# Decoder layer with 4-bit FFN weights: spilled tiles asked for earlier, scaled identity on ScalarE, products by halves of columns

**Profile.** The page is one execution under the profiler, slowest core; times in us unless marked ns, Lnnn a source line. Parts: engine busy times, 40 slices in busy tenths (PEclk is TensorE's granted clock), DMA queues, the critical chain, the costliest instruction groups (busy, mean ns, idle before and its releaser), DMA issues. The chain is left out here.

```text
span 421.8 us, 4427 instructions; the slowest of 8 cores (412.5 to 421.8 us)
## 1 busy us (share of the span) xinstructions
PE 339.3 (80%) x1270; PEld 194.8 (46%) x1270; DVE 300.1 (71%) x385; ACT 312.8 (74%) x341; POOL 261.1 (62%) x152
## 2 busy tenths in 40 slices
PE   3999999799999468666678249999799985827992
PEld 1446545788888236444433114444344433403441
DVE  0266959995666288999985789978769768587304
ACT  1554757876999565876898467999999999999200
POOL 2133673766888255655367255998887989789500
PEclk9999999989999858896989786999899999976998
DMA  7999995799996499631279116775863505569001
GB/s 201 292 328 297 311 312 165 184 291 329 338 345 210 92 326 335 219 99 51 46 237 338 79 56 183 213 249 178 284 214 99 163 7 183 187 240 332 12 0 50
DMA packets 27160, 85.13 MB, mean 202 GB/s; under 512 B 4032, under 2 KB 5440, under 8 KB 27072
## 3 DMA queue, kind: packets, MB, share of 16 engines
q1 hardware_dynamic: 27136, 84.85, 63.7%
HBM read 74.35 MB, written 7.86 MB: 195 GB/s over the span
## 5 line engine op out<-in xcount | busy, mean ns | idle before, releaser
L271 POOL TENSOR_TENSOR ring<-ring,scale_rows 128x1024 f32<-128x1024 f32 x66 | 172.2, 2609 | 93.8 <-DVE ring L251 92.7
L251 DVE TENSOR_TENSOR ring<-term_b,sum 128x1024 f32<-128x1024 f32 x66 | 80.7, 1222 | 37.2 <-ACT term_b L192 35.1
L192 ACT ACTIVATE bent<-code,slope_bias 128x1024 f32<-128x1024 int32 x66 | 75.4, 1142 | 29.6 <-DMA code<-in_codes 29.5
L242 DVE SCALAR_TENSOR_TENSOR sum<-term_a,sum 128x1024 f32<-128x1024 f32 x66 | 80.4, 1218 | 16.1 <-ACT term_a L192 15.0
L259 POOL TENSOR_SCALAR sum<-code 128x1024 f32<-128x1024 int32 x66 | 74.0, 1122 | 18.6 <-DMA code<-in_codes 13.3
L192 ACT ACTIVATE term_a<-bent,slope_bias 128x1024 f32<-128x1024 f32 x66 | 73.0, 1106 | 10.4 <-DVE sum L242 10.4
L192 ACT ACTIVATE bent<-bent,slope_bias 128x1024 f32<-128x1024 f32 x66 | 75.2, 1139 | 0.0
L1032 PE MATMUL gu<-ring,x2T 128*128 128x512 f32 (+1 forms) x160 | 66.9, 572 | 8.3 <-POOL ring L271 7.4
L192 ACT ACTIVATE term_b<-clamp_a,slope_bias 128x1024 f32<-128x1024 f32 x66 | 72.9, 1105 | 0.5 <-DVE ring L251 0.4
L228 DVE TENSOR_SCALAR clamp_a<-code 128x1024 f32<-128x1024 int32 x66 | 58.5, 886 | 20.8 <-DMA code<-in_codes 20.8
L431 PE MATMUL qkv_acc<-x_all,w_qkv_slots 128*128 128x512 f32 x128 | 58.1, 615 | 7.5 <-DMA x_all<-in_xT 6.9
(11 more groups left out here) (121 smaller groups left out, 332.5 us busy)
## 6 DMA issues: line engine op xcount, KB each, us to landing
code<-in_codes SPq DMA_DIRECT2D x66, 512.0 KB, 6.3
w_qkv_slots<-in_w_qkv SPq DMA_DIRECT2D x24, 512.0 KB, 10.4
spill<-ring SPq DMA_DIRECT2D x14, 512.0 KB, 10.0
late<-spill SPq DMA_DIRECT2D x14, 512.0 KB, 7.4
ctx_raw<-in_ctx SPq DMA_DIRECT2D x8, 512.0 KB, 5.6
wo_slots<-in_w_o SPq DMA_DIRECT2D x6, 512.0 KB, 9.2
scale_rows<-in_scales SPq DMA_DIRECT2D x5, 512.0 KB, 4.6
scale_rows<-in_scales SPq DMA_DIRECT2D x10, 256.0 KB, 6.9
```

Source lines behind the costliest of these rows:

```text
L192: self.nc.scalar.activation(out, src, ACT.Prelu, bias=self.bias[:, j:j + 1], scale=scale, alpha=alpha).then_inc(done, 1)
L242: self.nc.vector.scalar_tensor_tensor(out=total, in0=self.term_a[:], scalar=OFFSET, in1=total, op0=ALU.add, op1=ALU.add).then_inc(self.a_a ...
L251: self.nc.vector.tensor_tensor(self.ring[:, slot_of(p)], self.term_b[:], total, ALU.add).then_inc(self.b_added, 1)
L271: self.nc.gpsimd.tensor_tensor(slot, slot, rows, ALU.mult).then_inc(self.weight_ready, 1)
```

**Starting point.**

| what | us |
|---|---|
| time, median of 3 runs (lowest, highest) | 426.87 (425.34, 427.42) |
| profiled execution: time, span of its slowest core | 423.58, 421.8 |
| spans of the eight cores | 412.5 to 421.8 |
| busy: TensorE, VectorE, ScalarE, GpSimd | 339.3, 300.1, 312.8, 261.1 |
| chain of waits: y_first or gu L1060, one column half of one tile (two instructions) | 0.86 |
| chain of waits: last product ends at | 414.35 |
| chain of waits: end | 418.7 |

**Computes.**

```python
x = layernorm(x + attention(x, Wq, Wk, Wv, Wo))       # 16 heads, rotary, causal, S = 512
x = layernorm(x + matmul(fake_quant(x), fake_quant(ctx_4096)))   # 8-bit grid, K = 1024
def ffn(x):                                            # DFF = 2752, R = 16
    Wg, Wu, Wd = (NF4[codes] * absmax for g, u, d)     # blocks of 64, codes are int32
    h = relu(x @ Wg.T + x @ ga @ gb) * (x @ Wu.T + x @ ua @ ub)
    return h @ Wd.T + h @ da @ db
return layernorm(x + ffn(x))
```

**Patch.** One tile fewer is spilled, and one fewer is made beside the projections, so the FFN phase makes 33 tiles. Tiles 7 to 12 are asked for among the loads of codes. ScalarE makes the scaled identity, and VectorE takes the reciprocal ahead of the mask of the next head. The last five eighths of the output projection, the quantized product, and the last three tiles of the last FFN product go by column halves: all of the first half, then all of the second.

```diff
-SPILL = 14
+SPILL = 13
-A_TILES = 21
+A_TILES = 20
...
-            def project(p):
+            def project(p, halves=(0, 1)):
                 pe.wait_ge(out_copied, p + 1)
                 pe.wait_ge(wo_landed[p % WO], 16 * (p // WO + 1))
-                for n in range(2):
+                for n in halves:
                     last = nc.tensor.matmul(acc[:, n], oT[:, p], wo[p % WO][:, n * BANK:(n + 1) * BANK],
                                             start=p == 0, stop=p == PAIRS - 1)
-                last.then_inc(o_done, 1)
+                if 1 in halves:
+                    last.then_inc(o_done, 1)
+                elif p == PAIRS - 1:
+                    last.then_inc(o_first_done, 1)
...
-            for p in range(PAIRS):
+            for p in range(PAIRS - WO):
                 project(p)
+            for n in range(2):
+                for p in range(PAIRS - WO, PAIRS):
+                    project(p, halves=(n,))
...
-            for kt in range(KT):
-                pe.wait_ge(q_copied, kt // (KT // 2) + 1)
-                for n in range(2):
+            for n in range(2):
+                for kt in range(KT):
+                    if n == 0 and kt % (KT // 2) == 0:
+                        pe.wait_ge(q_copied, kt // (KT // 2) + 1)
                     last = nc.tensor.matmul(acc[:, n], q1T[:, kt], ctx_q[:, kt, n * BANK:(n + 1) * BANK],
                                             start=kt == 0, stop=kt == KT - 1)
-                    if kt == KT - 1:
-                        last.then_inc(acc_done, 1)
+                last.then_inc(acc_done, 1)
...
                 for stage in stages_at(i):
                     deq.term(act, stage)
+                h = i - 1
+                if 0 <= h < HEADS:
+                    act.wait_ge(inv_done, h + 1)
+                    wait(act, turned_done, h - SPREADS + 1)
+                    nc.scalar.activation(spread[:, h % SPREADS], ident[:], ACT.Copy, scale=row_sum[:, h:h + 1]
+                                         ).then_inc(spread_done, 1)
...
+                h = i - 1
+                if 0 <= h < HEADS:
+                    dve.wait_ge(exp_done, h + 1)
+                    nc.vector.reciprocal(row_sum[:, h:h + 1], row_sum[:, h:h + 1]).then_inc(inv_done, 1)
                 if i < HEADS:
                     dve.wait_ge(score_done, i + 1)
                     nc.vector.tensor_tensor_reduce(...)
-                h = i - 1
-                if 0 <= h < HEADS:
-                    dve.wait_ge(exp_done, h + 1)
-                    nc.vector.reciprocal(row_sum[:, h:h + 1], row_sum[:, h:h + 1]).then_inc(inv_done, 1)
-                    wait(dve, turned_done, h - SPREADS + 1)
-                    dve.wait_ge(inv_done, h + 1)
-                    nc.vector.tensor_scalar(spread[:, h % SPREADS], ident[:], row_sum[:, h:h + 1], None, ALU.mult
-                                            ).then_inc(spread_done, 1)
...
-            dve.wait_ge(o_done, PAIRS)
             for n in range(2):
+                dve.wait_ge(*((o_done, PAIRS) if n else (o_first_done, 1)))
                 nc.vector.tensor_tensor(half(x1, n), half(x1, n), acc[:, n], ALU.add).then_inc(x_added, 1)
...
+            between = {SPILL + first_down: range(LATE, LATE + 3), SPILL + first_down + 2: range(LATE + 3, min(LATE + 6, SPILL))}
             for p in range(EARLY, TILES):
                 deq.feed(sp, p)
...
                 if 0 <= p - EARLY - 6 < LATE:
                     load_late(p - EARLY - 6)
-            for i in range(LATE, SPILL):
+                for i in between.get(p, ()):
+                    load_late(i)
+            for i in range(LATE + sum(len(fs) for fs in between.values()), SPILL):
                 load_late(i)
...
-            down(by[14:])
+            down(by[14:19])
             pe.wait_ge(td_copied, 1)
             pe.wait_ge(db_landed, 16 * P // RP)
             for i in range(2):
+                down(by[19:], halves=(i,))
                 nc.tensor.matmul(y_ps[i], tdT[:], db[:, i * BANK:(i + 1) * BANK], start=False, stop=True
                                  ).then_inc(y_done, 1)
```

More of the change, by code:

```diff
@@ L593, in attention_phase @@
         o_done = sem("o_done")
+        o_first_done = sem("o_first_done")
         x_added = sem("x_added")
```

**Estimate beforehand.** The tail was taken to set the end, with the last weight replacing TensorE's wait for late tiles. Sum: 426.9 - 8.5 - 3 + 1.8 = 417.2, put at 418 us for a possible lower TensorE clock; range 412 to 423.

**After the run.** The edit saved 0.53% of the run time.

| | before | after |
|---|---|---|
| median of all runs beside each other, us | 426.46 (16 runs) | 425.41 (16 runs) |
| lowest, us | 423.9 | 421.94 |
| ratio, with 95% interval | | 0.9947 (0.9922 to 0.9973) |
| profiled execution: spans of the eight cores, us | 412.5 to 421.8 | 408.1 to 421.0 |

The change makes the kernel 0.53% faster, 2.3 us of 426.5. Some executions have a die (four of the cores) at a lower granted clock, whatever the kernel, and the ratios leave them out. Each ratio is taken against the kernel before, run beside it.

A forecast was written before the change was run, and what follows sets the result against it.

The forecast's parts named there:

- the tail: End of the FFN phase: late tiles asked for among the codes, the last weight setting the end; 8.5 us less.
- the output projection: Five second halves behind its last weight, about 5.2 us; an addition and a statistics pass leave; 1.8 us more.
- The last weight: FFN phase: with 33 tiles made, one every 4.16 us, the last weight moves from 396.9 to about 401.0.
- the way to a slower kernel: FFN phase: late loads wait in the queue, codes behind them come too late; end about 431 us; slower given 0.05.
- From the last weight to the end of the last product: FFN end: one column half 0.86, its low-rank product about 0.86, three second halves and their low-rank product 3.4 us.
- addition and norm: Kernel end, behind the last product: about 4.0 us, giving an end at 410.2.
- The saving behind the stage: Behind the output projection: one addition and one statistics pass of 0.69 us each leave the path.
- Attention: VectorE gives up 11.8 us of work to ScalarE; the heads loop through three engines; counted as 3 us less.
- The tile moved away from the projections: Stage of the projections: one tile fewer made there frees nothing, as TensorE bounds that stage.

**Why the prediction was wrong.**

The forecast was 418 us, 2% faster, with 423 as the upper end of the range. The kernel came out at 425.4 us, 0.53% faster (ratio 0.9947, interval 0.9922 to 0.9973). The directions of the forecast's parts were right. Two sizes were off: the tail, where the earlier loads of late tiles make the codes later, and the output projection, which was priced at the full clock of TensorE.

**The main cause of the measured outcome.** One large gain is nearly used up by two costs. Asking for the spilled tiles among the loads of codes is worth 8.5 us from the begin of the FFN phase to its end (with those loads put back behind the codes the kernel is 1.0151 of before, 2.0% above the changed one). This gain is net of the 2.5 us by which the same loads make the last weight later. Against it stand one more tile made in the FFN phase, which moves the last weight by 4.2 us, and the output projection by halves of columns, which costs 3.6 to 3.9 us net in the stages and 2.8 us in the time when made alone (1.0065 of before, interval 1.0039 to 1.009).

**The tail, forecast at 8.5 us less, gave 4.5.** The forecast said that TensorE's wait of 10.9 us for late tiles would go and that the last weight would set the end in its place. That was right; the chain of waits now runs through the making of the weights. The sum for it was 4.0 us too hopeful:

- The last weight was put one tile, 4.16 us, later; it came 6.65 later (151.2 us after the phase begins, 144.6 before; the difference is taken before rounding). With the late loads back behind the codes it comes at 148.7, exactly one tile later. So 2.5 us belong to the early loads: six transfers of 512 KB among the loads of codes make the codes land later (one after 9.5 us), and ScalarE's waits for codes grow to 2.6 us in the mean of the cores, from 0.7 with the loads put back. The forecast named this as the way to a slower kernel and gave it no share in the likeliest case.
- From the last weight to the end of the last product 5.1 us were forecast and 6.1 measured. On two cores of eight it is 7.8 and 7.9, on the others 5.5 to 5.6. On one of the two, the slowest core, TensorE had stood 3.65 us shortly before, and its first five products behind the last weight were 0.85 to 0.99 us apart, where 0.43 is the spacing at 2.4 GHz.
- The remaining 0.5 us is in the working itself. It put 4.0 us of addition and norm behind the last product, where the kernel before had 4.35 (414.35 to 418.7), and it took its figures from one core.

**The output projection, forecast at 1.8 us more, cost 4.2** (stage and the step behind it: 35.1 us to 39.3). The order of work was read rightly: five second halves now stand behind the last weight's landing, 3.2 us more than before. That cost came as forecast. It shows as TensorE's waits inside the stage, 0.6 us before and 3.8 after in the mean of the cores, since the ready work that used to fill them now comes behind them. The saving behind the stage, 1.5 us of addition and statistics, came as forecast too (20.0 to 18.5). What the forecast lacked is the clock: it priced the products at the full clock, and the lower one costs 2.6 us more in the stage than before. Behind the waits the granted clock was 0.64 to 0.68 on five of eight cores and 1.00 on three. The five take 21.0 to 23.9 us for the stage, the three 17.1 to 18.5. With the products whole again, all else changed, the stage took 15.8 us and the kernel ran at 0.988 of before (0.9826 to 0.9934). With only the last two pairs by halves, the waits were 1.1 us.

**Attention, forecast at 3 us less, gave 1.8.** With the identity made by VectorE again, and the reciprocal taken behind the mask as before, attention takes 74.1 us as before, so the 1.8 us belong to these two parts together. Against that run, attention did become about 3 us shorter up to its last wait, but there TensorE waited 2.4 us for VectorE to empty the accumulator, where with the identity on VectorE it waited 1.1. How much of the 1.8 us reaches the end isn't shown. The stage before attention was 1.0 us shorter, where the forecast had nothing; that the sum ahead of the projection, 2.8 us, is nearly the forecast is luck.

**The tile moved away from the projections** made the FFN phase one tile longer. That it shortened the projections isn't shown: they took 1.0 us less than before (138.4 for 139.4), but they took 138.4 us too in a kernel that still made all 21 tiles there. Moving it back would hardly pay. With the tile back, the cores at their usual clock had spans 0.6% below those of the kernel before (414.3 and 416.7 us), no better than the changed kernel's 0.53%; on one of them a seventh late tile landed too late and held TensorE up for 2.5 us.

The last three tiles by halves were never undone alone, so what they are worth isn't known.

The Trainium skill, "TensorE: Matmul & The Clock Gate", section "What's actually happening", says that the low clock is the default and that activity releases it. The traces agree: on the slowest core the granted clock was 0.63 in the 8 us behind the two waits, with rows of two products spaced 1.7 us where 0.86 is usual. What decides which core falls stays open: one that waited 1.71 and 1.40 us kept its clock and another that waited 2.48 and 1.39 didn't, but a third kept it behind a single wait of 2.56.

**What to carry to other kernels.**

Splitting a product so that its first half is done early helps only if the second halves have no wait for data in front of them; put ready work ahead of the wait, and split only what comes behind it. When loads are moved to where the queue has room in the profile, give the transfers already there a longer landing time in the sum, above all if a stage without slack lives on them. When a change makes TensorE wait longer, price the products behind the wait at the lower clock too, as a second case. A kernel whose cores differ by 13 us is compared stage by stage in the mean of the cores, not slowest core against slowest core, and a difference of 1 us in one stage is believed only when a second execution shows it.

**What the runs showed of the hardware.**

The same 128 x 128 scaling takes 391 to 409 ns on ScalarE, on the slowest core; on VectorE, on the slowest core before, it took 286 ns at best, 735 in the mean and 1735 at most. All those over 1 us lie under a GpSimd multiplication, as here in the timeline of the kernel before:

```profile
154.01 2.35 POOL L271 TENSOR_TENSOR ring<-ring,scale_rows 128x1024 f32<-128x1024 f32 x1 [1.29 <-DVE ring L251]
...
154.72 1.73 DVE L845 TENSOR_SCALAR spread<-ident,row_sum 128x128 f32<-128x128 f32 x1
...
160.31 0.29 DVE L845 TENSOR_SCALAR spread<-ident,row_sum 128x128 f32<-128x128 f32 x1
```

The first ends with the multiplication, at 156.4; the second, with no GpSimd work beside it, takes 0.29 us. On all eight cores, the 54 of 128 with no GpSimd instruction beside them took 285 to 289 ns. The Trainium skill, "GPSIMD Engine Reference", section "Specifications", lists GpSimd's SBUF interfaces as shared with VectorE; this trace agrees. So the slower engine for the operation alone can be the better one beside GpSimd.

Loads of 512 KB that are asked for one behind the other in the one queue land later and later. In the kernel before, on its slowest core, the seven late tiles landed 6.5 us (the first) to 12.3 us (the last) after being asked for. Asked for alone behind codes and six other late tiles, a seventh took 12.9 us.

Two neighbouring cores are granted nearly the same clock. In the 13 executions with the tile moved back and of the kernel before beside them, the means of cores lay between 0.78 and 0.93, and the two of a pair were never further apart than 0.023.
